# Attention over a graph: the second half of y made one step later, and its upper part taken one step later

## The chip, the cores and the metric

The kernel runs on one core of a Trainium2 chip. The metric is the device time of one execution in microseconds. Before the change three executions took 2122.21 (median), 2117.36 and 2123.9 us.

## The reference, cut to what matters

Two graph layers run one after the other on x of 8 batches x 1024 nodes x 64 features, each followed by a residual add and a layer norm. The change lies in the second, an attention with 8 heads and then one output attention:

```python
def gat_layer(x, graph, W, b):
    h = x @ W
    s = jnp.einsum('bnd,bmd->bnm', h, h) * graph
    s = jnp.where(s == 0.0, NEG_INF, s)
    a = jax.nn.softmax(s, axis=2)
    return jnp.einsum('bnm,bmd->bnd', a, h) + b
heads = jax.vmap(lambda W, b: gat_layer(flow_x, graph, W, b))(Wh, bh)
```

The heads' results go through a leaky ReLU, and a second `gat_layer` with `W_out` and a leaky ReLU make the output.

## The kernel before, in words

The scores x W W^T x^T are made as y^T x with y = (W W^T) x, so each pair of batch and head is one **unit** v: units 0 to 63 are the 8 heads of 8 batches, units 64 to 71 the output attention of the 8 batches. y (128 rows: the two 64-row parts of x side by side) has 1024 columns and is made in two halves of 512, each into the one PSUM bank 7. It is then kept as two 2-byte parts: y_hi, a rounded copy, and y_lo, what is left. For the first half both are VectorE's (`take_y_high` L1406 and `take_y_low` L1414); for the second half y_hi is ScalarE's (`take_y` L493) and y_lo is VectorE's. The next unit's y is made and taken while the present unit runs.

A unit has 8 **tiles** t of 128 nodes. For tile t, TensorE makes the scores (L827, four matmuls, two PSUM banks in turn), VectorE adds the mask and finds the largest (L1372, `mask`), ScalarE takes the exponential (L454, `exp`). Tiles 0 to 3 are then split into two 2-byte parts, the upper by ScalarE (`hi` L463), the lower by GpSimd (L1626), and turned by DMA transposes. Tiles 4 to 7 are turned by TensorE (`turn`, L840) and copied out of PSUM, half by VectorE (L1384) and half by ScalarE (L471). Tiles 0 to 3 are weighed with 2-byte matmuls (`weigh(v, 0, part)`, L857), tiles 4 to 7 with 4-byte matmuls (`weigh(v, 1, part)`, L862), the latter in the unit after, two parts at its tile 1 and two at its tile 3. At tile 4 the inverses of the sums are turned into rows in PSUM bank 7 (`repeat_inverse`, L869), at tile 5 comes the projection (L879).

Every engine works in the order in which its `unit` function writes the steps; semaphores hold a step until what it needs is there. Nothing overtakes. The steps around the change, with t the tile of unit v:

- TensorE (L903): t=0 scores of tile 2, first half of the next y; t=1 scores 3, weigh parts 0 and 1; t=2 scores 4, wait for the first y_lo, second half of the next y; t=3 scores 5, weigh parts 2 and 3; t=4 scores 6, turn tile 4, wait for the second y_lo, `repeat_inverse`; t=5 scores 7, turn tile 5, project; t=6 and t=7 the first two score tiles of the next unit, turns, and the first 2-byte weighing.
- ScalarE (L515): t=0 `hi` 0, `take_sum`, `exp` 1; t=1 `hi` 1, `exp` 2; t=2 `hi` 2, `exp` 3; t=3 `hi` 3, `take_y`, `exp` 4; t=4 `take_sum` (L482), `exp` 5, copy; and so on.
- VectorE (L1427): t=0 the sum's fold, `mask` 2; t=1 `take_y_high`, `mask` 3, first `take_y_low`; t=2 `mask` 4, an inverse; t=3 `mask` 5, second `take_y_low`; t=4 `mask` 6, copy of tile 4 (its `copied` is what turn 5 waits for), `normalise`; t=5 `mask` 7, copy.
- `scores(v, t)` waits until `mask(v, t - 2)` is done, since they share PSUM banks. `mask(v, t)` waits for the scores of its tile.

Three kinds of unit differ at tiles 3 and 4. In eight units (the first of batches 1 to 7, units 9, 17, ... 57, and unit 65) TensorE also makes the output attention's input h (`h_batch`, L898, at tiles 0 to 3); ScalarE and VectorE take it at tile 4 (L508, L1425), and TensorE waits for that before turn 4. In eight units (63 to 70) `back` is set: behind the 4-byte weighing of tile 3, TensorE waits until the second y_lo is done and transposes a batch of x into bank 7 (L938), and ScalarE takes it at the head of tile 4 (`take_back`, L510). Unit 71 is the last and makes no next y. The other 56 are called plain here. Units 0 and 63 to 71 are written out; the others are in loops, where an index such as `v % 2` is computed by the engine's sequencer at run time.

The few lines that set the order on TensorE:

```python
if t == 2 and not last:
    pe.wait_ge(s("y_out"), 2 * v + 3)
    make_y(v + 1, 1, next_out)
if t == 3 and back is not None:
    pe.wait_ge(s("y_out"), 2 * v + 4)
    for m in range(T):
        last_t = nc.tensor.transpose(ps[:, 7, :].bitcast(FP16)[:, m * P:m * P + P], ax[:, back, m * P:m * P + P], ident16[:])
```

Of the kernel before, what the change touches and what calls it, by code (L numbers as in the profile page):

```python
# [54 lines left out]
def residual_graph_layers(nc, a, out):  # L55
    ctx = ExitStack()
    with ctx:
        sems = {}

        def s(name):  # L60
            if name not in sems:
                sems[name] = ctx.enter_context(nc.semaphore(name))
            return sems[name]
# [226 lines left out]
        def _(act):  # L290
# [144 lines left out]
            def at(w, i, *rest):  # L435

                return w[(slice(None), i) + rest] if isinstance(i, int) else w[(slice(None), bass.ds(i, 1)) + rest].squeeze(1)
# [19 lines left out]
            def hi(v, t):  # L457

                act.wait_ge(s("probs"), 8 * v + t + 3)
                if t == 0 and started(v):  # L460
                    act.wait_ge(s("turned"), 128 * v)
                act.nop(nofuse=True)
                act.activation(d_hi[:, t, :], probs[:, t, :], ACT.Copy).then_inc(s("d_hi"), 1)  # L463
# [9 lines left out]
            def take_sum(v, cc):  # L473

                act.wait_ge(s("pv"), 8 * v + 4 * cc + 12)
                act.nop(nofuse=True)
                if cc == 0:
                    act.activation(low_sum[F:P, :], ps[F:P, 6, :], ACT.Copy).then_inc(s("osum"), 1)  # L478
                else:
                    act.wait_ge(s("normed"), v + 1)  # L480
                    act.nop(nofuse=True)
                    act.activation(osum[:, QUART:HALF], ps[:, 6, 0:QUART], ACT.Copy).then_inc(s("osum"), 1)  # L482
# [10 lines left out]
            def take_y(v, cc):  # L493

                act.wait_ge(s("y"), 2 * v + cc + 1)
                if not isinstance(v, int) or v >= 2:
                    act.wait_ge(s("scores"), 8 * (v - 1) + 1)
                act.nop(nofuse=True)
                act.activation(at(y_hi, v % 2, slice(cc * HALF, cc * HALF + HALF)), ps[:, 7, :], ACT.Copy).then_inc(s("y_hi"), 1)
# [10 lines left out]
            def take_back(b):  # L510

                act.wait_ge(s("h_t"), b + 1)
                act.activation(x2[:, b], ps[:, 7, :].bitcast(FP16), ACT.Copy).then_inc(s("h_x2"), 1)

            def unit(v, first=False, last=False, out_unit=False, h_batch=None, prev_out=None, next_out=None, back=None):  # L515
                prev_out = out_unit if prev_out is None else prev_out
                for t in range(T):
                    if t == 4 and back is not None:
                        take_back(back)
                    if t < BY_DMA:  # L520
                        hi(v, t)
                    if t == 0 and not first:
                        take_sum(v - 1, 0)
                    if t == 3 and not last:
                        take_y(v + 1, 1)
                    if t == 4 and not first:
                        take_sum(v - 1, 1)
                    if t == 4 and h_batch is not None:
                        take_h(h_batch, 0)
                        take_h(h_batch, 1)  # L530
                    if t == 6 and not first:
                        take_proj(v - 1, prev_out)
                    if t < 7:
                        exp(v, t + 1)
                    elif not last:
                        exp(v + 1, 0)
                    if t >= BY_DMA:
                        copy(v, t)
# [18 lines left out]
            with act.Fori(1, HEADS + 1) as v:  # L557
                unit(v)
# [31 lines left out]
        def _(pe):  # L590
# [7 lines left out]
            for c in range(2):  # L598
                last = nc.tensor.matmul(ps[0:E, 6 + c, :], ones[0:E, 0:E], mask_t[0:E, c * HALF:c * HALF + HALF], start=True, stop=True)
            last.then_inc(s("cnt_made"), 1)  # L600
            for q in range(2 * BP):
                if q == 4:
                    pe.wait_ge(s("eff_made"), 1)
                    for c in range(2):
                        last = nc.tensor.matmul(ps[0:E, 6 + c, :], tri[0:E, :], tmp_a[0:E, 1, c * HALF:c * HALF + HALF], start=True, stop=True)
# [5 lines left out]
                for i in range(4):  # L611
                    t = (q % 2) * 4 + i
                    last = nc.tensor.transpose(ps[:, q % 4, i * P:i * P + P],
                                               x_nat[:, t, q // 2 * 2:q // 2 * 2 + 2, :].rearrange("p b f -> p (b f)"), ident[:])
# [15 lines left out]
            for h in range(HEADS):  # L630
                last = nc.tensor.matmul(ps[:, 1, h * F:h * F + F], w_all[:, h, :], w_all[:, h, 0:F], start=True, stop=True)
# [11 lines left out]
            for bp in range(BP):  # L643
# [3 lines left out]
                for c in range(2):  # L647
                    last = nc.tensor.matmul(ps[:, 4 + c, :], node_block[:], x_t[:, bp, c * HALF:c * HALF + HALF], start=True, stop=True)
# [7 lines left out]
                for t in range(T):  # L656
                    last = nc.tensor.transpose(ps[:, 6 + t // 4, t % 4 * P:t % 4 * P + P], tmp_b[:, 0, t * P:t * P + P], ident[:])
# [10 lines left out]
                for t in range(T):  # L668
                    last = nc.tensor.matmul(ps[:, 0, bp * P:bp * P + P], tmp_c[:, 0, t * P:t * P + P], proj[:, t, bp, 0:P], start=(t == 0), stop=(t == T - 1))
                last.then_inc(s("agg_made"), 1)  # L670
            pe.wait_ge(s("agg_out"), 2 * BP)
            for b in range(B):
                last = nc.tensor.transpose(ps[0:F, 4, b * E:b * E + E], agg[:, b, :], ident[0:E, 0:E])
# [44 lines left out]
            for b in range(B):  # L718
                nc.tensor.matmul(ps[0:E, 7, b:b + 1], agg_t[:, b * E:b * E + E], a_ge[:], start=True, stop=True)
                last = nc.tensor.matmul(ps[0:E, 7, 8 + b:9 + b], tmp_b[:, 1, b * E:b * E + E], av[:], start=True, stop=True)  # L720
# [84 lines left out]
            for i in range(4):  # L805
                last = nc.tensor.transpose(ps[:, 6, i * P:i * P + P], tmp_b[:, 1, i * P:i * P + P], ident[:])
# [58 lines left out]
            def repeat_inverse(v):  # L865

                pe.wait_ge(s("wide"), 2 * v + 2)
                for i in range(4):
                    last = nc.tensor.transpose(ps[:, 7, i * P:i * P + P], rinv[:, i * P:i * P + P], ident[:])  # L869
                last.then_inc(s("rinv_rows"), 1)  # L870
# [32 lines left out]
            def unit(v, first=False, last=False, out_unit=False, h_batch=None, prev_out=None, next_out=None, back=None):  # L903
                o = out_unit
                prev_out = o if prev_out is None else prev_out
                next_out = o if next_out is None else next_out
                for t in range(T):
                    if t == 0 and not first:
                        weigh(v - 1, 0, 2, prev_out)
                        weigh(v - 1, 0, 3, prev_out)  # L910
                    if t < 6:
                        scores(v, t + 2, o)
                    elif not last:
                        scores(v + 1, t - 6, next_out)
                    if t < 4 and h_batch is not None:
                        make_h(h_batch, t)
                    if t == 7:
                        weigh(v, 0, 0, o)
                        weigh(v, 0, 1, o)
                    elif t < 4 and not first:  # L920
                        for cc, part in ((), ((1, 0), (1, 1)), (), ((1, 2), (1, 3)))[t]:
                            weigh(v - 1, cc, part, prev_out)
                    if t >= BY_DMA:
                        if t == BY_DMA and h_batch is not None:
                            pe.wait_ge(s("h_lo"), 2 * h_batch + 2)
                        turn(v, t)
                    if t == 0 and not last:
                        pe.wait_ge(s("y_out"), 2 * v + 2)
                        if not first:
                            pe.wait_ge(s("z"), v)  # L930
                        make_y(v + 1, 0, next_out)
                    if t == 2 and not last:
                        pe.wait_ge(s("y_out"), 2 * v + 3)
                        make_y(v + 1, 1, next_out)
                    if t == 3 and back is not None:
# [3 lines that stand above are left out]
                        last_t.then_inc(s("h_t"), 1)  # L939
                    if t == 4 and not first:  # L940
                        if last:
                            pe.wait_ge(s("z"), v)
                        else:
                            pe.wait_ge(s("y_out"), 2 * v + 4)
                        if back is not None:
                            pe.wait_ge(s("h_x2"), back + 1)
                        repeat_inverse(v - 1)
                    if t == 5 and not first:
                        project(v - 1, prev_out)
# [58 lines left out]
            v = v0 + B - 1  # L1008
# [716 lines left out]
```

## Time and profile before

| what | value |
|---|---|
| median of three executions | 2122.21 us |
| the profiled execution | 2125.12 us |
| its span, first to last instruction | 2123.1 us |
| mean granted TensorE clock | 0.959 |
| TensorE matmul busy | 1857.8 us (88%) |
| VectorE busy | 1551.9 us (73%) |
| ScalarE busy | 1512.8 us (71%) |
| GpSimd busy | 1414.8 us (67%) |

The second layer takes about the last four fifths of the span. Busy shares are means over the whole span; a wait counts only where the chain of work that ends last runs through it. PE is TensorE's matmuls, PEld its weight loads, DVE is VectorE, ACT ScalarE, POOL GpSimd, and a name with q is that engine's sequencer.

### The profile page before, as it was taken

How to read it: one execution, taken by the hardware profiler on the slowest of the kernel's cores; microseconds unless marked ns; L12 is line 12 of the kernel's file. 1: busy time of each engine (PE TensorE's matmuls, PEld its weight loads, DVE VectorE, ACT ScalarE, POOL GpSimd, SP SyncE). 2: the span in 40 equal slices, each digit the busy share in tenths (PEclk: the TensorE clock that was granted, in tenths of full speed). 3: DMA queues.
4: the chain of work that ended last, by engine and by line, in shares of the span. 5: the costliest groups of instructions: out<-in, count | busy, mean ns of one | idle time of the engine just before them, and what ended most of it. 6: DMA issues, size and time to landing. Idle time of an engine off the chain costs nothing.

```text
span 2123.1 us, 40546 instructions
## 1 busy us (share of the span) xinstructions
PE 1857.8 (88%) x10439; PEld 982.1 (46%) x10446; DVE 1551.9 (73%) x2831; ACT 1512.8 (71%) x2262; POOL 1414.8 (67%) x964
## 2 busy tenths in 40 slices
PE   7887666289999999999999999999999999999994
PEld 5443222144544554454455455445445545554552
DVE  4558997777776776777677677777767777776776
ACT  3214444278887887888788788878878887887883
POOL 0117997248786776878677677767867776786672
PEclk9979998689999999999999999999999999999997
DMA  8000000045544544544454454545445454454553
GB/s 211 28 0 1 0 0 1 10 80 95 102 86 79 112 81 79 105 93 94 79 104 84 79 109 84 104 79 95 91 78 108 84 105 88 84 105 76 94 90 70
DMA packets 635430, 166.97 MB, mean 79 GB/s; under 512 B 631920, under 2 KB 633200, under 8 KB 635376
## 3 DMA queue, kind: packets, MB, share of 16 engines
q1 hardware_dynamic: 629824, 165.10, 40.8%
q10 hardware_dynamic: 5552, 1.20, 0.4%
q8 instruction: 28, 0.46, 0.1%
q14 instruction: 26, 0.21, 0.0%
HBM read 13.13 MB, written 2.10 MB: 7 GB/s over the span
## 4 chain that ended last, share of the span: by engine, by line
PE 64%; DVE 15%; issue 9%; POOL 6%; ACT 2%; SPq 1%; DMA 1%; DVEq 1%; POOLq 0%; ACTq 0%
PE ps L827 18%; PE ps L840 13%; PE ps L857 11%; DVE masked L1372 7%; PE ps L862 6%; PE ps L879 4%; PE ps L898 3%; PE ps L639 2%; DVE y_lo L1418 2%; POOL adjT L1581 2%; POOL tmp_d L1577 2%; PE ps L869 2%; POOL d_lo L1626 2%; PE ps L887 1%; DVE osum L1397 1%
## 5 line engine op out<-in xcount | busy, mean ns | idle before, releaser
L1372 DVE CUSTOM_DVE_ANT_0 masked<-ps,adj_mask,cur_scale 128x1024 f32<-128x1024 f32 x576 | 737.1, 1280 | 210.6 <-PE ps L827 201.8
L1626 POOL TENSOR_TENSOR d_lo<-probs,d_hi 128x1024 f16<-128x1024 f32 x288 | 615.2, 2137 | 51.7 <-ACT d_hi L463 51.6
L1618 POOL TENSOR_SCALAR zm<-zc 128x512 f32<-128x512 f32 x142 | 272.5, 1919 | 371.1 <-ACT zc L491 318.0
L827 PE MATMUL ps<-ax,y_hi 128*128 (+1 forms) x1152 | 349.6, 385 | 1.1 <-ACT ax L545 1.1
L827 PE MATMUL ps<-ax,y_lo 128*128 (+1 forms) x1152 | 345.7, 382 | 0.0
L454 ACT ACTIVATE probs<-masked,shift 128x1024 f32<-128x1024 f32 x288 | 331.1, 1150 | 13.7 <-DVE shift L1376 2.3
L454 ACT ACTIVATE probs<-masked,neg_max 128x1024 f32<-128x1024 f32 x288 | 329.8, 1145 | 0.2
L840 PE MATMUL ps<-ident,probs 128*128 128x128 f32 x2304 | 307.0, 277 | 19.9 <-DVE ax L1425 14.9
L463 ACT ACTIVATE d_hi<-probs 128x1024 f16<-128x1024 f32 x288 | 304.4, 1057 | 20.3
L840 PEld LDWEIGHTS ps<-ident,probs 128*128 128x128 f32 x2304 | 268.1, 143 | 96.4 <-DVE pt L1384 24.1
L471 ACT ACTIVATE pt<-ps 128x512 f32<-128x512 f32 x288 | 171.3, 595 | 161.0 <-PE ps L840 160.8
L862 PE MATMUL ps<-pt,xs 128*64 128x256 f32 x2304 | 279.4, 385 | 0.5 <-DVE osum L1397 0.5
L1384 DVE COPY pt<-ps 128x512 f32<-128x512 f32 x288 | 198.3, 688 | 56.1 <-PE ps L840 55.0
L862 PEld LDWEIGHTS ps<-pt,xs 128*64 128x64 f32 x2304 | 154.1, 136 | 125.7 <-issue 59.1
L1621 POOL TENSOR_TENSOR cat<-zc,zm 128x512 f32 (+1 forms) x142 | 180.7, 1273 | 24.5 <-POOL zm L1618 21.8
L827 PEld LDWEIGHTS ps<-ax,y_lo 128*128 (+1 forms) x1152 | 113.7, 99 | 139.3 <-issue 5.8
L857 PE MATMUL ps<-pt_hi,x 128*128 128x512 f16 x576 | 171.3, 379 | 0.3 <-DMA pt_lo<-d_lo 0.3
L857 PE MATMUL ps<-pt_lo,x 128*128 128x512 f16 x576 | 171.3, 379 | 0.0
L827 PEld LDWEIGHTS ps<-ax,y_hi 128*128 (+1 forms) x1152 | 96.5, 99 | 159.2 <-issue 96.2
L1397 DVE TENSOR_TENSOR osum<-ps,low_sum 64x256 f32<-64x256 f32 x144 | 60.1, 417 | 120.6 <-ACT low_sum L478 119.6
L887 PE MATMUL ps<-ax,g_hi 128*128 (+1 forms) x128 | 49.9, 389 | 69.3 <-DVE y_lo L1418 68.2
L390 ACT ACTIVATE tmp_b<-tmp_a 128x1024 f32<-128x1024 f32 x40 | 42.4, 1059 | 82.3 <-DVE tmp_a L1267 82.3
(258 smaller groups left out, 2469.3 us busy)
## 6 DMA issues: line engine op xcount, KB each, us to landing
pt_hi<-d_hi SPq DMA_TRANSPOSE x288, 3.3
pt_lo<-d_lo SPq DMA_TRANSPOSE x288, 3.3
adjT<-in_adjT SPq DMA_DIRECT2D x8, 512.0 KB, 7.2
tmp_d<-in_adj SPq DMA_DIRECT2D x8, 512.0 KB, 3.4
x_nat<-in_x SPq DMA_DIRECT2D x8, 256.0 KB, 7.8
out<-x SPq DMA_DIRECT2D x4, 512.0 KB, 4.5
mask_t<-in_HT SPq DMA_DIRECT2D x2, 256.0 KB, 4.5
w_all<-in_WhT ACTq DMA_DIRECT2D x2, 256.0 KB, 6.2
```

The costliest lines, as they stand in the source:

```text
L454: act.activation(probs[:, t % 4, :], masked[:, t % 2, :], ACT.Exp, scale=-1.0, bias=(shift if t < BY_DMA else neg_max)[:, t % 2:t % 2 + 1] ...
L463: act.activation(d_hi[:, t, :], probs[:, t, :], ACT.Copy).then_inc(s("d_hi"), 1)
L471: act.activation(pt[:, T // 2:T, t % 4 * P:t % 4 * P + P], ps[:, 5, :].rearrange("p (m n) -> p m n", n=P), ACT.Copy).then_inc(s("copied_b" ...
L827: last = nc.tensor.matmul(ps[:, 2 * (t % 2) + c, :], at(y, v % 2, slice(t * P, t * P + P)), at(ax, batch_of(v, out_unit), slice(c * HALF, ...
L840: last = nc.tensor.transpose(ps[:, 4 + m // 4, m % 4 * P:m % 4 * P + P], probs[:, t % 4, m * P:m * P + P], ident[:])
L857: last = nc.tensor.matmul(ps[:, 6, :], at(x2, batch_of(v, out_unit), m, slice(0, P)), w[:, m, :], start=(w is pt_hi and m == 0), stop=(w i ...
L862: last = nc.tensor.matmul(ps[g * F:g * F + F, 6, 0:QUART], xs[:, m, :], pt[:, m, g * QUART:g * QUART + QUART], start=(m == 0), stop=(m == ...
L1372: nc.vector.tensor_tensor_reduce(out=masked[:, t % 2, :], in0=ps[:, 2 * (t % 2):2 * (t % 2) + 2, :].rearrange("p a b -> p (a b)"), in1=adj ...
L1384: nc.vector.tensor_copy(pt[:, 0:T // 2, t % 4 * P:t % 4 * P + P], ps[:, 4, :].rearrange("p (m n) -> p m n", n=P)).then_inc(s("copied"), 1)
L1618: g.tensor_scalar(zm[:], zc[:, cc, :], 0.0, -0.99, ALU.min, ALU.mult).then_inc(s("zm"), 1)
L1621: g.tensor_tensor(where, zc[:, cc, :], zm[:], ALU.add).then_inc(s("cat"), 1)
L1626: g.tensor_tensor(d_lo[:, t, :], probs[:, t, :], d_hi[:, t, :], ALU.subtract).then_inc(s("d_lo"), 1)
```

## The change

TensorE makes the second half of the next y at tile 3 and no longer at tile 2: behind the scores of tile 5 and the 4-byte weighing, and in the `back` units just ahead of the wait and the transposes into bank 7. ScalarE takes its upper part at the head of tile 4 and no longer between `hi` 3 and `exp` 4: behind `exp` 4, and ahead of `take_back`, `take_sum` and `take_h`. VectorE's order is as it was. No instruction is added or removed.

```diff
@@ -515,14 +515,14 @@
                 for t in range(T):
+                    if t == 4 and not last:
+                        take_y(v + 1, 1)
                     if t == 4 and back is not None:
                         take_back(back)
                     if t < BY_DMA:
                         hi(v, t)
                     if t == 0 and not first:
                         take_sum(v - 1, 0)
-                    if t == 3 and not last:
-                        take_y(v + 1, 1)
                     if t == 4 and not first:
                         take_sum(v - 1, 1)
@@ -929,7 +929,7 @@
-                    if t == 2 and not last:
+                    if t == 3 and not last:
                         pe.wait_ge(s("y_out"), 2 * v + 3)
                         make_y(v + 1, 1, next_out)
                     if t == 3 and back is not None:
```

## Rows read from the trace of the kernel before

**Rows 1.** The page, the chain that ended last, by engine.
```profile
PE 64%; DVE 15%; issue 9%; POOL 6%; ACT 2%; SPq 1%; DMA 1%; DVEq 1%; POOLq 0%; ACTq 0%
```
**Rows 2.** The waits: engine, line, waited for, us in total, times, longest.
```profile
PE ps L887 <- DVE y_lo L1418: 68.2, 57, 1.9
```
**Rows 3.** Timeline of a plain unit, TensorE: start, duration, line, idle before.
```profile
1060.42 0.39 PE L887 MATMUL ps<-ax,g_hi 128*128 x1 [1.25 <-DVE y_lo L1418]
1060.86 0.59 PE L827 MATMUL ps<-ax,y_hi 128*128 x2
...
1063.70 0.60 PE L827 MATMUL ps<-ax,y_hi 128*128 x2
...
1065.45 0.60 PE L869 MATMUL ps<-ident,rinv 128*128 128x128 f32 x4
...
1065.88 0.59 PE L827 MATMUL ps<-ax,y_hi 128*128 x2
...
1066.86 0.86 PEld L840 LDWEIGHTS ps<-ident,probs 128*128 128x128 f32 x8 [0.45 <-DVE pt L1384]
```
**Rows 4.** Timeline of the same unit, ScalarE.
```profile
1061.09 1.06 ACT L463 ACTIVATE d_hi<-probs 128x1024 f16<-128x1024 f32 x1
1062.17 0.60 ACT L499 ACTIVATE y_hi<-ps 128x512 f32 x1
1062.67 1.14 ACT L454 ACTIVATE probs<-masked,neg_max 128x1024 f32<-128x1024 f32 x1
...
1063.93 0.39 ACT L482 ACTIVATE osum<-ps 128x256 f32<-128x256 f32 x1
```
**Rows 5.** Timeline of the same unit, VectorE.
```profile
1059.37 0.09 DVE L1372 DVE_READ_ACCUMULATOR2_ANT neg_max<- 128x1 f32 x1
...
1059.59 0.69 DVE L1418 TENSOR_TENSOR y_lo<-ps,y_hi 128x512 f32 x1
1060.19 1.28 DVE L1372 CUSTOM_DVE_ANT_0 masked<-ps,adj_mask,cur_scale 128x1024 f32<-128x1024 f32 x1
...
1064.91 1.28 DVE L1372 CUSTOM_DVE_ANT_0 masked<-ps,adj_mask,cur_scale 128x1024 f32<-128x1024 f32 x1 [0.95 <-PE ps L827]
...
1066.12 0.69 DVE L1384 COPY pt<-ps 128x512 f32<-128x512 f32 x1
```
**Rows 6.** Line 1418 by operation: the sequencer's own, ns min/median/max.
```profile
L1418 DVEq FUSED_REGOPS  x48: 75/75/76, 465.7 to 1863.8; - x48
```
**Rows 7.** Timeline of the back unit 63.
```profile
1884.83 0.60 ACT L499 ACTIVATE y_hi<-ps 128x512 f16<-128x512 f32 x1
...
1885.46 0.69 DVE L1418 TENSOR_TENSOR y_lo<-ps,y_hi 128x512 f16<-128x512 f32 x1
...
1886.20 0.62 PE L938 MATMUL ps<-ident,ax 128*128 128x128 f16 x8 [0.38 <-DVE y_lo L1418]
```
**Rows 8.** Timeline of a unit that also makes h.
```profile
1011.44 0.39 PE L887 MATMUL ps<-ax,g_hi 128*128 x1
...
1012.21 0.60 ACT L499 ACTIVATE y_hi<-ps 128x512 f16<-128x512 f32 x1 [2.97 <-PE ps L888]
...
1014.60 1.90 PE L862 MATMUL ps<-pt,xs 128*64 128x256 f32 x16
...
1016.66 0.39 ACT L482 ACTIVATE osum<-ps 128x256 f32<-128x256 f32 x1 [2.72 <-PE ps L862]
...
1016.94 1.38 ACT L508 ACTIVATE ax<-ps,h_inv 64x512 f32 x2
...
1019.57 1.71 PE L840 MATMUL ps<-ident,probs 128*128 128x128 f32 x8 [2.10 <-DVE ax L1425]
```
**Rows 9.** Busy time of each engine by stretch, with the granted clock after the count.
```profile
1020.00:1023.40 3.40, 3.40 (x14) 2.48 (x14) 2.04 (x4) 1.73 (x3) 0.00 (x0) 0.52 0.00 0
...
1758.00:1762.00 4.00, 4.00 (x25) 2.28 (x24) 3.47 (x9) 2.93 (x5) 0.00 (x0) 1.00 0.01 2
```
**Rows 10.** Timeline, TensorE at turn 4 of unit 57, which makes h.
```profile
1756.94 1.09 PE L840 MATMUL ps<-ident,probs 128*128 128x128 f32 x8 [1.76 <-DVE ax L1425]
```

## The prediction

> **What bounds the kernel now.** I read the page's chain first, then the waits, then one unit of each kind in order of time. The chain is TensorE's for 64% and VectorE's for 15% [rows 1]: TensorE sets the pace, with short detours through VectorE. The wait that the change is about is one of them: in 57 units TensorE stands before the second half of the next y until VectorE has done the first y_lo, 68.2 us in all, 1.2 us a unit [rows 2]. In a plain unit it ends its scores of tile 4 at 59.17, stands 1.25 us, and starts y at 60.42 [rows 3] (I leave out the leading 10 of such times). The reader should also see the second place where that unit waits: the weight loads of turn 5 are idle for 0.45 us until VectorE's copy of tile 4 [rows 3], which comes behind mask 6 [rows 5]. The matmuls lose less: scores 7 start at 65.88 and take four steps of 0.22 (two took 60.42 to 60.86), 0.87, so turn 5 could start at 66.75 and starts at 66.86 [rows 3]. So a gain at y reaches the next unit only as far as mask 6 comes earlier as well.
>
> **A plain unit, step by step (56 of them).** Nothing is added; three steps trade places.
>
> TensorE goes from scores 4 straight to scores 5, and that waits for mask 3, whose accumulator read ends at 59.46 [rows 5]. TensorE followed y_lo's end (59.59 + 0.69) by 0.14 [rows 3, 5], so scores 5 start at 59.60 in place of 60.86, and of the 1.25 us some 0.4 are left. Scores 5 and the two weighings took 2.84 (60.86 to 63.70) [rows 3]: y starts at 62.44. ScalarE could begin on a y 0.77 after its first matmul (11.44 to 12.21) [rows 8], so at 63.21.
>
> ScalarE, though, no longer has take_y behind hi 3 but exp 4. Exp 4 takes the place at 62.17 and is followed by the next instruction 1.26 later (62.67 to 63.93) [rows 4]: take_y starts at 63.43. ScalarE is what comes last here, not TensorE, by 0.2.
>
> VectorE's order is unchanged, so the second y_lo stands in front of mask 6, and mask 6, the copy of tile 4 and turn 5 queue behind it. In the written-out unit y_lo starts 0.63 after take_y (84.83 to 85.46) [rows 7]. In a loop the sequencer computes an index first, 0.075 us for this line [rows 6], so far hidden and now behind the wait; with its gap I count 0.12. So y_lo starts at 64.18, and mask 6, 0.60 behind it (59.59 to 60.19) [rows 5], at 64.78. Before, it started at 64.91 [rows 5]. The gain is 0.13.
>
> From mask 6 the copy follows by 1.21 and turn 5 by 0.74 more [rows 3, 5], both unchanged. TensorE is not the later one: repeat_inverse now waits for y_lo's end plus 0.14, 65.01 in place of 65.45, and itself (0.43) and scores 7 (0.87) [rows 3] bring TensorE to 66.31, while the copy allows 66.73. Take_sum and exp 5 slip by 0.1 behind take_y and are covered by the same wait; from turn 5 on everything is as before, 0.13 earlier. TensorE stood 1.25 + 0.11; now it stands 0.43 at scores 5, 0.4 at repeat_inverse (scores 6 and turn 4 take 1.75 from 62.88) and 0.42 at turn 5.
>
> Bounds: 0.25 if the index costs nothing behind the wait, 0.0 if TensorE's own index work after the wait for mask 3, which no row shows by itself, and ScalarE's behind exp 4 together take the 0.13. I take 0.13. For 56 units: **-7.3 us**, between -14 and 0.
>
> **Units that make h (7 without back).** There TensorE has no wait at y; y only adds work. Moving y (0.44) behind the weighing lets that start 0.44 earlier, at 14.16, end 1.9 later at 16.06, and y is ready for ScalarE at 16.83. Take_y holds the next instruction for 0.50 (62.17 to 62.67) [rows 4], so take_sum, which started at 16.66, starts at 17.33, and take_h, 0.28 behind, at 17.61 and no longer at 16.94 [rows 8]. VectorE's part of h and then turn 4 (19.57, after a stand of 2.10) hang on that [rows 8]. Each unit is 0.67 longer: **+4.7 us**. VectorE's y_lo, ready by 18.1, is ahead of its part of h and costs nothing.
>
> **Back units (63, 64, 66 to 70: seven).** The transposes into bank 7 wait for the second y_lo, and did so by 0.38 before [rows 7]. Take_y moves from 84.83 behind exp 4, 1.26 later, to 86.09; y is there by then, since scores 5 and weighing come earlier as in the plain unit. Y_lo follows by 0.63 and the transposes by 0.74 [rows 7], at 87.46 where they were at 86.20. No other work of TensorE stands between y and this wait, so it stands about 2.4 us, and all behind it moves by 1.26: **+8.8 us**.
>
> **Unit 65** makes h and has back. Its transposes now need the whole round from y: 0.77 to take_y, 0.63 to y_lo, 0.74 to the transposes, 2.14, less the 0.44 that y was moved: **+1.7 us**. The last unit has no next y.
>
> **The clock.** The granted clock was 0.52 in the 3.4 us after the h unit's stand of 2.10, all of them busy; after unit 57's stand of 1.76 it was 1.00 [rows 8 to 10]. These are the chip's two levels, 1.2 and 2.4 GHz. Half the clock for 3.4 busy us costs 1.7 us. The seven back units get a new stand of 2.4, longer than one that fell. The Trainium skill's page "TensorE: Matmul & The Clock Gate", section "HAM oscillation — how this bites in real kernels", says that pauses of the matmul stream put the clock back to its lower level. By that rule all seven fall; by the rows I can't be as sure, because the h units lie at the same place of a repeating batch, so that one fall stands for all of them. I count half of them, 3.5 x 1.7 = **+6.0 us**, between 0 and +11.9. The h units' stand gets longer (about 2.9), so their falls stay.
>
> **Sum.** -7.3 + 4.7 + 8.8 + 1.7 + 6.0 = +13.9 us on the profiled execution's 2125.12 (its span 2123.1 and 2.0 around it), 2139.0. That execution was 2.9 above the median of the runs, 2122.21; on the median the forecast is **2136 us**, 0.65% slower. The measurement can tell about 0.3% (6.4 us) from no change.
>
> **Rivals.** (1) *Same mechanism, no clock falls*: +7.9, 2130 us. For it: 2.4 is near the border, and 1.76 did not fall. (2) *Near nothing*: the index costs nothing and the clock holds, -14 + 15.2 = +1.2, 2123 us. (3) *Worst*: no gain in the plain units and all seven falls, 15.2 + 11.9 = +27.1, 2149 us. (4) *Faster*: TensorE's pause was what cost, and ScalarE and VectorE don't hold it. Its place is turn 5 of the plain units. If only TensorE's path decided, turn 5 would start at 66.3 (repeat_inverse at 65.01, its own and scores 7's 1.3), 0.55 earlier, 56 times: -30.8 + 15.2 = -15.6, 2107 us. It decides if mask 6 starts by 64.36, so take_y by 63.0, before exp 4 ends; the order on both engines speaks against it. The Trainium skill's page "Perfetto Trace Analysis", section "Optimization Strategy", says to find the gaps on the busiest engine and let what they wait for start sooner. By it the whole gap is the prize, 56 x 1.25 = 70 us; the second wait [rows 3] says that it isn't.
>
> **How the numbers follow.** The forecast 0.45, rival 1 0.22, rival 2 0.12, rival 3 0.13, rival 4 0.05, anything else 0.03. The range goes from 2122, just under rival 2 (an h unit's fall may also go away, -1.7), to 2149, rival 3. Slower by over 0.3% takes the forecast, rival 3 and most of rival 1 (its +7.9 is little above 6.4): 0.74. Within: rival 2 and the rest of rival 1: 0.20. Faster: 0.06.
>
> **What would show it.** The wait of L887 for y_lo is gone from the waits. In a plain unit scores 5 start 0.4 after scores 4 end, y_hi starts right behind exp 4, y_lo 0.7 behind that, turn 5 waits about as long as before, and a unit is 0.1 shorter. VectorE appears in the waits as waiting for ScalarE's y_hi, 56 times. In the back units L938 waits about 2.4 us and the unit is 1.26 longer, or 3.0 where the clock falls; in the h units L508 comes 0.7 later. I am wrong if the plain unit changes by more than 0.3 either way, or if the back units don't grow.

## The result, and the profile after

The changed kernel takes 2130.15 us (median of ten executions, 2126.95 to 2132.74) against 2123.31 (2117.36 to 2125.76): ratio 1.0034, 95% interval 1.0023 to 1.0045. It is slower by 7 us. The forecast had it slower too, by 14 us, and its range (2122 to 2149) holds the measured time.

The chain that ended last, from the page of the kernel after, has ScalarE in it, which it had hardly before [rows 1]:

```profile
PE 51%; DVE 17%; issue 13%; ACT 10%; POOL 5%; DVEq 1%; SPq 1%; DMA 1%; ACTq 1%; POOLq 0%
```

The waits of the kernel after (engine, line, what it waited for, us in total, times, longest us):

```profile
DVE y_lo L1418 <- ACT y_hi L499: 116.0, 72, 3.5
...
PE ps L827 <- DVE neg_max L1372: 23.6, 58, 1.3
...
PE ps L938 <- DVE y_lo L1418: 16.8, 8, 2.2
...
PE ps L840 <- DVE pt L1384: 13.4, 57, 1.1
...
PE ps L887 <- DVE y_lo L1418: 0.7, 1, 0.7
```

The reader should see that the wait of [rows 2], 68.2 us in 57 units, is down to one of 0.7, and that four others stand in its place: TensorE before scores 5 (0.4 a unit), before the back units' transposes (2.1 a unit, where it was 0.38 in [rows 7]), and before turn 5 (0.2 a unit), and VectorE 1.6 us a unit before y_lo, for ScalarE.

A plain unit of the kernel after in order of time (start, duration, engine and line, idle before). ScalarE:

```profile
1055.50 1.06 ACT L463 ACTIVATE d_hi<-probs 128x1024 f16<-128x1024 f32 x1
1056.46 1.14 ACT L454 ACTIVATE probs<-masked,neg_max 128x1024 f32<-128x1024 f32 x1
...
1057.76 0.60 ACT L499 ACTIVATE y_hi<-ps 128x512 f32 x1
```

VectorE:

```profile
1053.77 0.09 DVE L1372 DVE_READ_ACCUMULATOR2_ANT neg_max<- 128x1 f32 x1
...
1058.52 0.69 DVE L1418 TENSOR_TENSOR y_lo<-ps,y_hi 128x512 f32 x1 [1.37 <-ACT y_hi L499]
1059.13 1.27 DVE L1372 CUSTOM_DVE_ANT_0 masked<-ps,adj_mask,cur_scale 128x1024 f32<-128x1024 f32 x1
```

TensorE:

```profile
1054.00 0.60 PE L827 MATMUL ps<-ax,y_hi 128*128 x2 [0.43 <-DVE neg_max L1372]
...
1056.85 0.39 PE L887 MATMUL ps<-ax,g_hi 128*128 x1
...
1059.35 0.65 PE L869 MATMUL ps<-ident,rinv 128*128 128x128 f32 x4 [0.15 <-DVE y_lo L1418]
...
1061.07 1.09 PE L840 MATMUL ps<-ident,probs 128*128 128x128 f32 x8 [0.20 <-DVE pt L1384]
```

These answer to [rows 3 to 5]. Count from the same place of the unit, the accumulator read of mask 3 (59.37 before, 53.77 after): y starts at 3.08, where it was 1.05; mask 6 at 5.36, where it was 5.54; turn 5 at 7.30, where it was 7.49. So y comes two microseconds later, and turn 5 comes 0.2 earlier.

**Where the time went.** VectorE's y_hi (L1412) comes once a unit, so the step from one to the next is a unit's length. One such step of the kernel before, 21.87, and one of the kernel after, 21.67:

```profile
1057.56 0.69 DVE L1412 CAST y_hi<-ps 128x512 f32 x1 [0.31 <-issue]
...
1079.43 0.69 DVE L1412 CAST y_hi<-ps 128x512 f32 x1 [0.30 <-issue]
```

```profile
1051.96 0.69 DVE L1412 CAST y_hi<-ps 128x512 f32 x1 [0.31 <-issue]
...
1073.63 0.69 DVE L1412 CAST y_hi<-ps 128x512 f32 x1 [0.30 <-issue]
```

The steps of both traces, summed by kind of unit (us). The step of unit v runs from the L1412 at its tile 1 to the one at tile 1 of the next unit:

| stretch | before | after | difference |
|---|---|---|---|
| up to the second L1412 | 440.4 | 438.4 | -2.0 |
| unit 0 | 20.1 | 20.7 | +0.6 |
| 50 plain units, 1 to 56 | 1093.7 | 1084.3 | -9.4 |
| 5 plain units, 58 to 62 | 108.6 | 108.7 | +0.1 |
| 7 units that make h | 217.2 | 219.7 | +2.5 |
| back units 63, 64, 66 to 69 | 133.0 | 142.6 | +9.6 |
| unit 65 | 32.1 | 33.4 | +1.3 |
| last L1412 (tile 1 of unit 70) to the end | 78.0 | 80.4 | +2.4 |
| span | 2123.1 | 2128.2 | +5.1 |

A plain unit went from 21.87 to 21.67. A back unit went from 22.14 to 23.27, and where the clock fell, to 24.7. By a fall I mean a stretch in which the granted clock is about half: it was 0.51 from 1747.80 to 1751.20, behind turn 4 of h unit 57, which begins at 1746.98. The last stretch of the table holds back unit 70, with its 1.1 and a fall. The first one ends before the first step that the change moves: in the other profiles of this study it measured 437.0 to 440.6, so its -2.0 isn't the change's. From there on the changed kernel is 7.1 us longer, close to the 6.8 between the medians.

### The profile page after: what moved, and what is told of

It reads as the page before. It is cut to its first block, busy times and chain, and to the rows that moved or that the text cites. A ratio compares the mean times of both kernels' runs of the same rounds, so it can differ in the third digit from the quotient of the medians.

```text
span 2128.2 us, 40553 instructions
## 1 busy us (share of the span) xinstructions
PE 1871.9 (88%) x10446; PEld 981.1 (46%) x10446; DVE 1546.6 (73%) x2831; ACT 1503.7 (71%) x2262; POOL 1415.7 (67%) x964
## 4 chain that ended last, share of the span: by engine, by line
PE 51%; DVE 17%; issue 13%; ACT 10%; POOL 5%; DVEq 1%; SPq 1%; DMA 1%; ACTq 1%; POOLq 0%
PE ps L827 12%; PE ps L857 12%; PE ps L840 11%; DVE masked L1372 7%; ACT probs L454 5%; PE ps L879 4%; PE ps L898 3%; PE ps L639 2%; POOL adjT L1581 2%; PE ps L869 2%; DVE y_lo L1418 2%; PE ps L862 2%; POOL tmp_d L1577 2%; ACT d_hi L463 2%; ACT y_hi L499 2%
## 5 line engine op out<-in xcount | busy, mean ns | idle before, releaser
L1418 DVE TENSOR_TENSOR y_lo<-ps,y_hi 128x512 f32 (+1 forms) x144 | 99.4, 690 | 116.0 <-ACT y_hi L499 116.0
```

## The experiments

Theory A is the forecast's: behind y, the order on ScalarE (exp 4, then take_y) and VectorE (y_lo, then mask 6) is what limits. Theory B is the rival that only TensorE's own order matters.

**TensorE's move alone** (from the kernel before):

```diff
-                    if t == 2 and not last:
+                    if t == 3 and not last:
                         pe.wait_ge(s("y_out"), 2 * v + 3)
                         make_y(v + 1, 1, next_out)
```

> TensorE's move alone: the second half of y at tile 3, ScalarE's take_y back between hi 3 and exp 4. Theory A (what limits is the order on ScalarE and VectorE behind y): take_y now waits for y, 0.8 us longer than it would for exp 4's place, and exp 4 stands behind it by 1.5 us; turn 4 waits for exp 4 and turn 5 comes about 0.4 later than before in the 56 plain units (+23 us), take_h 1.9 later in the units that make h (+13), the back units' transposes 0.5 later (+3.4): about 2163 us against 2123, L840 shows waits for L454. Theory B (only TensorE's own order matters, ScalarE's place for take_y is covered): same as the changed kernel, 2130, and no wait of L840 for L454.

Measured: 2167.69 us, ratio 1.0217 (1.0196 to 1.0238). A plain unit takes 22.39. TensorE waits for exp 4 before turn 4, as A has it, by the waits of this kernel:

```profile
ACT y_hi L499 <- PE ps L888: 116.8, 63, 7.5
...
PE ps L840 <- ACT probs L454: 76.3, 58, 3.9
```

B falls here. TensorE's move only pays with ScalarE's: alone it costs 0.52 us in each plain unit (A had expected 0.4).

**ScalarE's move alone** (from the kernel before):

```diff
                 for t in range(T):
+                    if t == 4 and not last:
+                        take_y(v + 1, 1)
...
-                    if t == 3 and not last:
-                        take_y(v + 1, 1)
```

> ScalarE's move alone: take_y at the head of tile 4, y still made at tile 2. Theory A: nothing in the plain units (y_lo is ready before the scores of tile 6 are, mask 6 stays where it is), nothing in the h units, and in the seven back units the transposes wait 1.1 to 1.3 us longer, since take_y sits behind exp 4: +8 to +9 us, 2132 against 2123, the plain unit stays at 21.87. Theory B: nothing moves, 2123 within 2 us.

Measured: 2131.45 us, ratio 1.0036 (1.0021 to 1.005). A plain unit takes 21.87, an h unit what it did before, a back unit 23.27. Unit 0 takes 20.51 where it was 20.05, which A didn't expect: its mask 6 stands behind y_lo too, and is 0.5 later. In this kernel's back unit 63 TensorE stands before the transposes for 1.51 us where it was 0.38 [rows 7]:

```profile
1885.74 0.62 PE L938 MATMUL ps<-ident,ax 128*128 128x128 f16 x8 [1.51 <-DVE y_lo L1418]
```

So the back units' 1.13 belongs to ScalarE's half of the change alone. TensorE's half adds nothing to it there; it only makes the stand longer (2.18), since TensorE no longer waits ahead of scores 5 and the weighing and so comes to the transposes earlier. In this profile no back unit's clock fell with the stand of 1.51.

**The change everywhere but in the back units** (from the changed kernel; `late` stands for the condition; both kernels below differ in it alone):

```diff
-                    if t == 4 and not last:
+                    if t == 4 and not last and late:
                         take_y(v + 1, 1)
...
+                    if t == 3 and not last and not late:
+                        take_y(v + 1, 1)
...
-                    if t == 3 and not last:
+                    if t == (3 if late else 2) and not last:
                         pe.wait_ge(s("y_out"), 2 * v + 3)
```

Here `late` is `back is None`.

> The change everywhere but in the eight back units, which keep both steps in their old places. Theory A: what the back units lost goes (7 x 1.13, unit 65's 1.3, three falls of the clock at 1.4, some 13 us): 2130 - 13 = 2117, 6 us under the kernel before; plain unit 21.67, h unit's step still 0.6 longer, back units 22.14. Theory B (the cost is spread over all units that were changed): 8 of 71 units undone give back under 1 us, 2129.

Measured: 2114.52 us, ratio 0.9959 (0.9944 to 0.9974). A plain unit takes 21.67, a back unit 22.14, an h unit 31.92 as in the changed kernel. Eight units of 72 turn the change from a loss to a gain.

**In the plain units only**, `late` being `back is None and h_batch is None`.

> The change in the plain units only; the units that make h and the back units keep their old places. Theory A: only the gain of the plain unit is left, 56 x 0.20 = 11 us: 2112 against 2123, give or take 3 us for falls of the clock that come or go. Theory B: no gain, 2123 to 2129.

Measured: 2108.55 us, ratio 0.9933 (0.9918 to 0.9948). A plain unit takes 21.67. It is 3.5 lower than expected, and the steps of the h units say why: five of seven are 29.3 to 29.7, and two, units 17 and 41, are 31.32. The clock fell in two of them, where it fell in six of the kernel before, though their order and their stand of TensorE (2.10 us) are the same in both kernels. Of the 16.8 us between these two profiled spans, four falls fewer make 6.7; the plain units make 9.2. On another chip it was run once more:

> The change in the plain units only, once more, to stand on the same chip as the next run: 2107 to 2110, plain unit 21.67.

Measured: 2107.98 us, ratio 0.9937 (0.992 to 0.9954). A plain unit takes 21.67. Again two of seven h units are at 31.3, units 9 and 41 this time.

**VectorE takes the upper part too, in the plain units** (from the kernel just above; ScalarE's take_y there is left out):

```diff
+            def take_y_high_second(v):
+                dve.wait_ge(s("y"), 2 * v + 2)
...
+                nc.vector.tensor_copy(at(y_hi, v % 2, slice(HALF, N)), ps[:, 7, :]).then_inc(s("y_hi"), 1)
...
                     if t == 3 and not last:
+                        if back is None and h_batch is None:
+                            take_y_high_second(v + 1)
                         take_y_low(v + 1, 1)
```

> As the run with the change in the plain units only (2108.5), but VectorE takes the upper part itself, in front of y_lo; ScalarE no longer has that step there. Theory A (in the plain unit ScalarE's order, exp 4 ahead of take_y, is what comes last, by 0.1 to 0.2): y starts at 62.44 of the plain unit worked out before, VectorE's cast 0.8 to 1.0 later at 63.2 to 63.4, y_lo 0.7 behind it, mask 6 at 64.5 to 64.7 where the changed kernel has 64.7: the plain unit loses 0 to 0.2 us, 2098 to 2109. Theory B (TensorE's y comes last, ScalarE's step is covered): VectorE's cast replaces ScalarE's at the same time and costs its own 0.69, which is longer than ScalarE's 0.60: the plain unit gets longer by 0.1, 2114.

Measured: 2100.01 us, ratio 0.9893 (0.9876 to 0.9909). That lies inside A's range, but the plain unit is only 21.64, 0.03 less. It was run once more beside the run before:

> VectorE takes the upper part in the plain units, once more beside the run before. Its plain unit was 21.64 against 21.67, worth under 2 us, but its time was 8.5 lower. If the rest was the clock (falls in the lead-in and in the units that make h), plain units differ by 0.03 again and the remaining gap lies in steps whose granted clock differs; if it belongs to the edit, the same steps are shorter again, clock or not: 2100 against 2108.

Measured: 2100.26 us against 2107.98 on the same chip, ratio to the kernel before 0.9899 (0.9882 to 0.9915). The two profiles differ in span by 7.2 us. From the steps: 50 plain units -3.2, of which 0.03 each is half and the rest lies in the unit behind each h unit (21.39 for 21.70); the five plain units of batch 7 -1.0; unit 0 -0.5; back unit 69 +0.4; the h units -1.6, one fall less; the stretch up to the second L1412 -1.1. So some 4.3 us belong to the edit; 1.6 lie in a fall and the rest ahead of any changed step. Both profiles with this edit have one fall in the h units, both without it have two; whether the edit brings that about stays open. It is the fastest complete kernel of the study, 1.0% under the kernel before the change.

**Without the upper part** (the change in the plain units only, which from unit 1 on leave out the upper part of the second half of y, so y_lo is taken from an old one; shortened):

```diff
+            def take_y_low_alone(v):
+                half = slice(HALF, N)
+                dve.wait_ge(s("y"), 2 * v + 2)
+                nc.vector.tensor_tensor(at(y_lo, v % 2, half), ps[:, 7, :], at(y_hi, v % 2, half), ALU.subtract).then_inc(s("y_out"), 1)
+                dve.sem_inc(s("y_hi"), 1)
```

> The change in the plain units only, and from unit 1 on the plain units leave out the upper part of the second half of y (nobody copies it; y_lo is the difference to an old one), so that y_lo waits for y alone and not for ScalarE. Theory A (the chain take_y, y_lo, mask 6, copy, turn 5 sets the plain unit): y_lo starts 0.7 earlier, mask 6 is then held by the scores of tile 6, 0.63 earlier than in the changed kernel, and turn 5 with it: plain unit 21.04 in place of 21.67, 55 x 0.63 = 35 us, about 2074 against 2108.5. Theory B (the rest of the saved wait is lost elsewhere, at scores 5 behind mask 3 or in TensorE's own work): the plain unit stays within 0.1 of 21.67, 2103 to 2109.

Measured: 2073.7 us, ratio 0.9771 (0.9755 to 0.9787). A plain unit takes 21.05. VectorE in a plain unit of this kernel (its L1420 is this y_lo, L1374 the mask):

```profile
1041.62 0.69 DVE L1420 TENSOR_TENSOR y_lo<-ps,y_hi 128x512 f32 x1 [0.47 <-PE ps L890]
1042.51 1.28 DVE L1374 CUSTOM_DVE_ANT_0 masked<-ps,adj_mask,cur_scale 128x1024 f32<-128x1024 f32 x1 [0.19 <-PE ps L829]
```

Mask 6 is held by the scores here and no longer by y_lo, and the 0.62 us that it gains are the unit's. This is the chain of the forecast shown at work: take_y, y_lo, mask 6, copy, turn 5. B allowed 0.1.

**The changed kernel once more, for the clock.**

> The changed kernel once more, for the falls of TensorE's clock: if a fall hangs on where a stand of 2 to 3 us happens to lie, other units fall than in the first profile (there 5 of the 7 h units, unit 65 and 3 back units), while plain (21.67) and unfallen back units (23.27) keep their length to 0.02. If it hangs on the stand's length alone, the same units fall again.

Measured: 2129.68 us, a single execution. A plain unit takes 21.67. The clock fell in four h units (five in the first profile), two of which had kept it there. It didn't fall in unit 65, where it had, and it fell in five back units, where it had in three. So the same stand of TensorE goes either way: it isn't the stand's length alone. Turn 4 of the h units 25 and 33, in the first profile of the changed kernel:

```profile
1015.76 1.09 PE L840 MATMUL ps<-ident,probs 128*128 128x128 f32 x8 [2.69 <-DVE ax L1425]
...
1197.83 1.65 PE L840 MATMUL ps<-ident,probs 128*128 128x128 f32 x8 [2.69 <-DVE ax L1425]
```

TensorE stood 2.69 us ahead of both. The same matmuls take 1.09 in the first and 1.65 in the second, and the stretches behind them have these clocks, 1.00 and 0.61 (the figure behind the five engines' busy times):

```profile
1014.00:1018.00 4.00, 2.23 (x17) 1.80 (x18) 3.81 (x6) 2.74 (x5) 0.00 (x0) 1.00 0.00 0
1199.00:1202.40 3.40, 3.40 (x18) 2.42 (x17) 1.71 (x3) 1.73 (x3) 0.00 (x0) 0.61 0.00 0
```

Unit 25 is 30.24 long and unit 33 31.92: a fall costs 1.7 there, and 1.4 in a back unit (24.7 less 23.27).

## Why the prediction was right, and where it was off

- **Plain units**: forecast -0.13 each, measured -0.20 in 50 of them, -9.4 us. All 56 together, which the sum had at -7.3, came to -8.7. The walk held at every step: scores 5 start with 0.43 left of the wait (0.4 forecast), y 2.85 behind them (2.84), take_y 1.30 behind exp 4 (1.26), y_lo 0.76 behind that (0.75), mask 6 0.61 behind (0.60), turn 5 1.94 behind (1.95). What was off by 0.1 is exp 4's start: 0.96 behind hi 3, where I took the 1.08 that take_y had needed in that place. Of the 1.25 us that TensorE got back it kept 0.2. Units 60 to 62 gain only 0.04: they are in a loop of their own, where TensorE's stand before was shorter (1.15), and take_y, y_lo and mask 6 come 0.08 later than in the other plain units. The first unit of that loop, 59, is 0.18 longer, with ScalarE idle for 0.37 ahead of take_y. Unit 0 is 0.46 longer even without a fall, from ScalarE's move.
- **Units that make h**: forecast +0.67 each, measured +0.6, 31.92 against 31.32 where both fell. But +4.7 in the sum became +2.5, because I let their falls stay. They had fallen in six of seven, now in five. TensorE's stand there is 2.69, where I had about 2.9.
- **Back units**: forecast +1.26 each, measured +1.13, since exp 4 starts about 0.1 sooner behind hi 3 than I had it, as in the plain units. TensorE's stand is 2.18, where I had 2.4. In back unit 64 of the kernel after, take_y starts at 1900.99 and the transposes 1.38 behind it (1.37 forecast), in the row that answers to unit 63's in [rows 7]:

```profile
1902.37 0.62 PE L938 MATMUL ps<-ident,ax 128*128 128x128 f16 x8 [2.18 <-DVE y_lo L1418]
```

- **Unit 65**: forecast +1.7, measured +1.35.
- **The clock** is the term that was mis-sized. I counted +6.0, 3.5 new falls and none lost. In the first profile it was three in the back units, one more at unit 57, two fewer in other h units: two net, some +2.6 us. The second profile has two net as well (five more in the back units, two fewer in h units, one fewer at unit 65). I also priced a fall at 1.7 everywhere, and in a back unit it costs 1.4. The step of the working that failed is the one that took the length of a stand as what decides: 2.69 us did and did not, and 2.10 us was followed by a fall in six of six units of the kernel before and in two of six of the kernel with the change in the plain units only. Nor does the place in the batch settle it, as I had supposed of the h units. What does settle it, no run here shows. Of the Trainium skill's page "TensorE: Matmul & The Clock Gate", section "HAM oscillation — how this bites in real kernels", the trace bears out that pauses can put the clock down, not that each does. That section's own case is a kernel that waits for DMA longer than TensorE stands in any of these units, so "all seven fall" was my reading of it and not what it says; the seven falls did not come.
- **The sum**: +13.9 forecast, +5.1 in the two profiled spans, +6.8 between the medians. Behind the first stretch of the table the spans differ by 7.1: of the 6.8 that are missing to the forecast, the clock is 3.4, the plain units 1.4, the back units 0.9, and the h units and unit 65 the rest. All of these erred the same way. The rival without falls had +7.9, 2130 us, and the median is 2130.15. That it hit so near was luck: there were falls, but falls also went away.
- **The rival on the other side** (TensorE's pause in full, 2107) did not come. It needed mask 6 by 64.36 of the plain unit; mask 6 stands at 64.73 on that scale (5.36 behind the accumulator read). The Trainium skill's page "Perfetto Trace Analysis", section "Optimization Strategy", sends the reader to the gaps of the busiest engine; that the gap of 1.25 closed and only 0.2 was gained shows that the next wait has to be walked as well. Without the upper part a plain unit is 0.82 shorter than before the change, where the rival had 0.55: once ScalarE's step no longer holds mask 6, and ScalarE is spared the step besides, TensorE's pause does pay.

## What to carry to other kernels

A wait that is removed is worth the distance to the next one in the same cycle: walk on from it, on every engine, until the first step that another engine still holds, and only then multiply by the number of units. A step that is right for the common unit is to be held against the rare ones by itself: 56 units gained 9 us, 15 lost 16 with their falls, and keeping the old order in those turned 0.3% of loss into 0.7% of gain, of which some 0.3% is falls of the clock that no longer came. Where a move takes two engines, look at both halves: here one half alone costs 2.2%, and the other half alone costs 0.36%, as much as the whole change.

## What the hardware showed that was not expected

- The same stand of TensorE of 2.69 us was followed by half the clock in one h unit and by the full clock in another of the same profile; after 2.18 us in back units it fell three times of seven in one profile and five times in the next. A fall costs 1.7 us in an h unit and 1.4 in a back unit. So two executions of one kernel differ in place and number of falls, and a difference of 2 to 3 us between kernels can be nothing more than that.
- In 48 units of the changed kernel y_lo started 0.76 us after ScalarE's upper part did. In the written-out units it was 0.61 to 0.63, and 0.63 also in units 9, 10, 17, 18 and so on up to 50, which are in a loop as well, but in one that moves by whole batches. The sequencer's own instruction stands at this line 48 times [rows 6], so the index is computed in those 48 units and not in all the looped ones. It seems to be what costs the 0.13 us behind a wait; no run takes it away by itself.
- The weight loads' idle time overstates a wait: it is 0.45 us before turn 5 in [rows 3], where the matmuls lost 0.11 (an estimate from their steps of 0.22 us in the same rows).
